# Two heads on the two 64-row halves of TensorE's array, for second attention's scores and for all row maxima

**Profile.** How to read it: one execution, slowest core, us unless ns; L and a number is a source line. 1 busy time by engine, 2 the same in 40 slices (tenths; PEclk the granted TensorE clock), 3 DMA queues, 4 the chain that set the end, 5 groups by cost and what they waited for, 6 DMA issues and landing times.

```text
span 334.1 us, 6676 instructions; the slowest of 8 cores (330.8 to 334.1 us)
## 1 busy us (share of the span) xinstructions
PE 294.1 (88%) x1602; PEld 187.7 (56%) x1602; DVE 235.2 (70%) x426; ACT 155.9 (47%) x307; POOL 154.6 (46%) x219
## 2 busy tenths in 40 slices
PE   4639999989999999989899987888999999999950
PEld 4538887758686775755565462553444545454340
DVE  5474797768999689759466746957778879764153
ACT  2324333421353036353352355546576675776912
POOL 7774449547467779999979933100000000000014
PEclk9996999999999999999999999959999999999995
DMA  5936778440610072413200022043200000000002
GB/s 127 283 82 159 174 171 207 116 94 2 144 49 1 14 177 64 105 25 73 57 0 3 4 72 57 8 97 89 64 2 2 4 0 1 3 2 3 0 0 63
DMA packets 15259, 21.68 MB, mean 65 GB/s; under 512 B 3244, under 2 KB 6764, under 8 KB 15224
## 3 DMA queue, kind: packets, MB, share of 16 engines
q1 hardware_dynamic: 15224, 21.27, 26.6%
HBM read 3.81 MB, written 0.52 MB: 13 GB/s over the span
## 4 chain that ended last, share of the span: by engine, by line
PE 62%; DVE 9%; issue 8%; SPq 7%; POOL 6%; DMA 4%; ACT 3%; DVEq 0%; POOLq 0%; ACTq 0%
PE ring L966 9%; PE ring L1073 8%; PE attn L982 8%; SPq L850 6%; PE ring L1010 6%; PE attn L956 5%; PE ring L1022 5%; PE ring L936 4%; PE ring L937 3%; PE ring L1044 2%; DMA x<-x_dram 2%; PE ring L999 2%; PE ring L1055 2%; PE ring L1026 2%; POOL probs L1262 2%
## 5 line engine op out<-in xcount | busy, mean ns | idle before, releaser
L1132 ACT ACTIVATE probs<-ring 128x512 f32<-128x512 f32 (+1 forms) x208 | 107.6, 589 | 75.6 <-PE ring L966 26.5
L1513 DVE TENSOR_REDUCE mx<-ring 128x1 fp32r<-128x512 f32 x128 | 79.7, 682 | 29.1 <-PE ring L1073 28.9
L1262 POOL TENSOR_TENSOR probs<-probs 128x256 f32<-128x256 f32 (+2 forms) x64 | 58.2, 925 | 12.9 <-ACT probs L1132 9.6
L1301 POOL TENSOR_SCALAR var<-moments 128x4 f32<-128x4 f32 x10 | 2.3, 234 | 127.5 <-DVE moments L1397 127.1
L1458 DVE TENSOR_REDUCE mx<-ring 128x1 f32<-128x512 f32 x64 | 33.6, 579 | 6.2 <-PE ring L1022 6.1
L1280 POOL TENSOR_TENSOR rqk<-rtmp 128x256 f32<-128x256 f32 x32 | 26.0, 821 | 22.8 <-DVE rtmp L1435 20.6
L982 PE MATMUL attn<-probs,v 128*32 128x512 f32 x256 | 34.1, 604 | 2.3 <-ACT probs L1132 2.3
L956 PE MATMUL attn<-probs,v 128*64 128x512 f32 (+3 forms) x192 | 34.9, 495 | 0.0
L1473 DVE RECIPROCAL ot<-ring 128x256 f32<-128x256 f32 x16 | 27.3, 1735 | 7.5 <-PE ring L1037 7.4
L1435 DVE TENSOR_TENSOR rtmp<-ring,rope 128x512 f32<-128x512 f32 x32 | 21.8, 686 | 11.0 <-PE ring L1010 9.8
L936 PE MATMUL ring<-steps,k 128*128 128x512 f32 (+2 forms) x64 | 23.7, 370 | 0.1
(11 more groups left out here) (133 smaller groups left out, 545.9 us busy)
## 6 DMA issues: line engine op xcount, KB each, us to landing
steps<-hilo SPq DMA_DIRECT2D x24, 256.0 KB, 3.4
steps<-hilo SPq DMA_DIRECT2D x24, 128.0 KB, 3.4
k<-hilo SPq DMA_DIRECT2D x8, 256.0 KB, 3.8
steps<-hilo SPq DMA_DIRECT2D x32, 64.0 KB, 2.0
rope<-rope_in_dram SPq DMA_DIRECT2D x2, 512.0 KB, 8.9
k<-hilo SPq DMA_DIRECT2D x8, 128.0 KB, 3.4
k<-hilo SPq DMA_DIRECT2D x16, 64.0 KB, 2.0
qs<-hilo SPq DMA_DIRECT2D x16, 64.0 KB, 2.0
```

Of the source, the lines that this page charges most:

```text
L1132: nc.scalar.activation(probs[:, SLOT_OF[u], c0:c1], bank_of(item)[:, c0:c1], ACT.Exp, scale=SCALE1 if item[0] == "unit1" else SCALE2).then ...
L1262: add(a[:, q0:], a[:, q0:], probs[:, SLOT_OF[u], c0:c0 + HALF - q0], ALU.add).then_inc(sum_done, 1)
L1513: last = V.tensor_reduce(mx2[:, a, b, HT * h + qb:HT * h + qb + 1], m[:, :], AX_X, ALU.max)
```

**Timings so far.**

- time, median of 3 (lowest, highest): 337.06 us (335.41, 337.07)
- the profiled execution: 336.91 us, its span on the slowest core 334.1 us
- busy in the span: PE 294.1 us (88%), PEld 187.7, DVE 235.2 (70%), ACT 155.9 (47%), POOL 154.6 (46%)
- chain that ended last, by engine: PE 62%, DVE 9%, issue 8%, SPq 7%, POOL 6%, DMA 4%, ACT 3%
- the same by line: L966 9%, L1073 8%, L982 8%, L850 (stack copies of second attention) 6%, L1010 5%, L956 5%, L1022 5%
- mean granted clock of TensorE, all cores: 0.942 to 0.967

**Task.**

```python
def attn1(x):                       # 8 heads of 64, causal
    q, k = rope(x @ Wq.T), rope(x @ Wk.T); v = x @ Wv.T
    scores = where(causal, einsum('bhqd,bhkd->bhqk', q, k) * 64 ** -0.5, -inf)
    return concat_heads(softmax(scores) @ v) @ Wo.T

def ffn(x):                         # 8 heads of 16, not causal, 4 experts by position
    for e in range(4):              # expert e: 256 tokens, the first 128 >> e features
        xm = (layernorm(x[:, 256*e:256*e+256]) * norm_w + norm_b)[..., :128 >> e]
        q[e], k[e], v[e] = (xm @ w[:, :128 >> e].T + b for each of q, k, v)
    o = softmax(q @ k.T * 128 ** -0.5) @ v
    return concat(pad(o_e[..., :m] @ o_w[:m, :m] + o_b[:m]) + x_e for each e)

x = x + layernorm(attn1(layernorm(x)))
x = x + layernorm(ffn(layernorm(x)))
```

**Patch.**

- In second attention a head's stack is 48 rows (three products of parts, without low times low) and one row for each half's maxima. Heads 0 and 1 of a group of four lie on partitions 0 to 63, heads 2 and 3 on 64 to 127, and the score and maxima matmuls read 48 to 50 rows of their half.
- In first attention the odd head's stack is turned over (high parts on partitions 64 to 127), and the maxima matmul reads only 64 rows, the products of high parts. The scores still read 128 rows.
- Heads that lie on opposite halves follow each other in the lists, and the scheduler gives the second of a pair a large priority (`boost_of`).
- The stacks have no zero rows: the 32 memsets of `clear` go. A copy of a head's stack moves 32 and 16 rows where it moved 32 and 32. The rows of ones become 6 small copies (`mark2`), and each row of maxima goes by two copies in place of one. The stacks of second attention lie elsewhere in the same buffers.
- The masks are made by ScalarE; the mask of the maxima is the keys' mask as the weights against an identity between zeros.
- `TIME`, `PULL`, `SLACK`, `RESERVED` and `STAY` have other values, so the order is another on every engine (the tables of `PULL` are left out below).

```diff
-TERMS = 4 * D2
+TERMS = 3 * D2
...
+PAIRED = (0, 2, 1, 3)
+UNITS2 = [("unit2", a, b, g, kb, h) for a, b, g in BLOCKS2 for kb in range(HT) for h in PAIRED]
...
-    return [("max1", n, h, qb, b) for h in range(2) for qb in range(HT) for b in range(half_of(n) + 1)] + [("top1", n)]
+    return [("max1", n, h, qb, b) for qb in range(HT) for b in range(half_of(n) + 1) for h in range(2)] + [("top1", n)]
...
-    return [("max2", a, b, h, qb) for h in range(4 * g, 4 * g + 4) for qb in range(HT)] + [("top2", a, b, g)]
+    return [("max2", a, b, 4 * g + h, qb) for r in range(2) for qb in range(HT) for h in (r, r + 2)] + [("top2", a, b, g)]
...
+def side_of(item):
+
+    if (item[0] == "max1" and not item[2]) or (item[0] == "max2" and item[3] % 4 < 2) or (item[0] == "unit2" and item[5] < 2):
+        return 2
+    return int(item[0][:4] != "unit")
+
+
+def boost_of(item):
+
+    return 0.0 if side_of(item) == 2 or item[0] not in ("max1", "max2", "unit2") else 1000.0
...
-                    side = p[0][0][:4] != "unit"
                     open_banks = sorted(bank_free)
-                    start = max(start, open_banks[RESERVED if side else 0])
+                    start = max(start, open_banks[(0, RESERVED, max(RESERVED, 1))[side_of(p[0])]])
                 turned = e == "P" and mode_of(p[0]) != mode
-                key = (start, STAY * turned - behind[p])
+                key = (start, STAY * turned - behind[p] - (boost_of(p[0]) if e == "P" else 0.0))
...
-SLACK, RESERVED, STAY = 0.91, 0, 484.1
+SLACK, RESERVED, STAY = 1.36, 1, 322.0
...
-        qmask = sb("qmask", [P, 3 * P], F32R)
-        identr = sb("identr", [P, P], F32R)
+        ipad = sb("ipad", [P, 3 * P], F32R)
+        identr = ipad[:, P:2 * P]
         parts = sb("parts", [P, 2])
         ones = sb("ones", [P, D1])
-        zero = sb("zero", [P, 1])
+        zero = sb("zero", [P, H2 * HALF // P // 2])
...
-        ks = [k0[:, 0:H1 // 2].rearrange("p h x t -> p (h x) t"),
-              steps[:, 0:H2 * HALF].rearrange("p (h t) -> p h t", t=HALF)]
-        qs = [qs0[:], steps[:, H2 * HALF:2 * H2 * HALF].rearrange("p (h t) -> p h t", t=HALF)]
+
+        ks = [k0[:, 2 * c:2 * c + 2].rearrange("p h x t -> p (h x) t") for c in range(2)]
+        qs = [qs0[:, 4 * c:4 * c + 4] for c in range(2)]
...
+        def lane(h):
+            return slice(D1 * h, D1 * h + D1)
+
+        def place_of(h):
+
+            return 64 * (h % 4 // 2), h // 4 * 2 + h % 2
...
                     if w == "q":
                         dst = qq[:, n % NQ, h].bitcast(F32)
-                        sp.dma_start(dst[0:D1], src[rows, 0:1, :].to_broadcast([D1, 2, HALF])).then_inc(done, 16)
-                        sp.dma_start(dst[D1:P, 0, :], src[rows, 1, :]).then_inc(done, 16)
+                        sp.dma_start(dst[rows], src[rows, 0:1, :].to_broadcast([D1, 2, HALF])).then_inc(done, 16)
+                        sp.dma_start(dst[other, 0, :], src[rows, 1, :]).then_inc(done, 16)
                     else:
                         dst = keys(n, h, c).bitcast(F32)
-                        sp.dma_start(dst[0:D1], src[rows, :, :]).then_inc(done, 16)
-                        sp.dma_start(dst[D1:P, 0, :], src[rows, 0, :]).then_inc(done, 16)
+                        sp.dma_start(dst[rows], src[rows, :, :]).then_inc(done, 16)
+                        sp.dma_start(dst[other, 0, :], src[rows, 0, :]).then_inc(done, 16)
...
-                sp.wait_ge(cleared, after("cleared", ("clear", w, c)))
+                if w == "k":
+
+                    sp.wait_ge(s_ready, first_unit(PAIRS + c + 1))
+                else:
+
+                    sp.wait_ge(m_ready, after_all("m_ready", [ROTS[-1]] + values(0) + values(1)))
...
-                    for k in range(2):
-                        part = 1 if w == "q" else k
-                        sp.dma_start(dst[2 * D2 * k:2 * D2 * k + 2 * D2, 4 * g + h, :], src[rows, part, :])\
-                            .then_inc(stacked2[c, w, g], 16)
+                    row, at = place_of(4 * g + h)
+                    sp.dma_start(dst[row:row + 2 * D2, at, :], src[rows, int(w == "q"), :]).then_inc(stacked2[c, w, g], 16)
+                    once = slice(rows.start, rows.start + D2)
+                    sp.dma_start(dst[row + 2 * D2:row + TERMS, at, :], src[once, int(w == "k"), :])\
+                        .then_inc(stacked2[c, w, g], 16)
 
...
+                if k == "mark2":
+
+                    c = item[1]
+                    sp.wait_ge(const_done, CONSTS)
+                    sp.wait_ge(s_ready, first_unit(PAIRS + c + 1))
+                    for side in range(2):
+                        for b in range(c + 1):
+                            row = 64 * side + TERMS + b
+                            sp.dma_start(ks[c][row:row + 1].bitcast(F32), (ones if b == c else zero)[:, 0:zero.shape[1]])\
+                                .then_inc(ones_placed[c], 16)
...
-                    row = TERMS + 32 * b
-                    sp.dma_start(qs[a][row:row + 1, 4 * g:4 * g + 4, :].bitcast(F32),
-                                 mrow2[:, TOPS2.index(item) % 2, :].bitcast(F32)).then_inc(maxrow2[a, b, g], 16)
+                    for side in range(2):
+                        row = 64 * side + TERMS + b
+                        sp.dma_start(qs[a][row:row + 1, 2 * g:2 * g + 2, :].bitcast(F32),
+                                     mrow2[2 * HT * side:2 * HT * side + 2 * HT, TOPS2.index(item) % 2, :].bitcast(F32))\
+                            .then_inc(maxrow2[a, b, g], 16)
...
-                mm(s[:, :], ks[b][:, 4 * g + h, kb * P:(kb + 1) * P], qs[a][:, 4 * g + h, :],
+                    pe.wait_ge(ones_placed[b], MARKED2[b])
+                row, at = place_of(4 * g + h)
+                rows = slice(row, row + TERMS + b + 1)
+                mm(s[:, :], ks[b][rows, at, kb * P:(kb + 1) * P], qs[a][rows, at, :],
                    start=True, stop=True).then_inc(s_ready, 1)
...
-                    last = mm(m[:, 0:multiplied], qq[:, n % NQ, h, 0, qb * P:(qb + 1) * P],
-                              keys(n, h, b)[:, 0, 0:multiplied], start=True, stop=True)
+                    last = mm(m[:, 0:multiplied], qq[lane(h), n % NQ, h, 0, qb * P:(qb + 1) * P],
+                              keys(n, h, b)[lane(h), 0, 0:multiplied], start=True, stop=True)
                     if b == c:
                         at = multiplied - w
-                        last = mm(m[:, multiplied - 2 * P:multiplied], identr[:], qmask[:, at:at + 2 * P],
+                        last = mm(m[:, multiplied - 2 * P:multiplied], kmask[:, P:2 * P], ipad[:, at:at + 2 * P],
                                   start=False, stop=True, skip_group_check=True)
...
-                    last = mm(m[:, :], qs[a][:, h, qb * P:(qb + 1) * P], ks[b][:, h, :], start=True, stop=True)
+
+                    row, at = place_of(h)
+                    rows = slice(row, row + TERMS)
+                    last = mm(m[:, :], qs[a][rows, at, qb * P:(qb + 1) * P], ks[b][rows, at, :], start=True, stop=True)
...
+                if k == "masks":
+                    act.wait_ge(mask_loaded, 16)
+                    act.wait_ge(ident_loaded, 16)
+                    act.wait_ge(masks_zeroed, 2)
+                    nc.scalar.copy(identr, ident[:])
+                    nc.scalar.copy(kmask[:, P:2 * P], mask32[:]).then_inc(evac_done, 1)
+                    return
...
-            def clear(item):
-
-                _, w, c = item
-                if w == "k" or c:
-
-                    pool.wait_ge(s_ready, first_unit(STEPS if c else PAIRS + PAIRS // 2))
-                if (w, c) == ("q", 0):
-
-                    pool.wait_ge(m_ready, max(after("m_ready", i) for i in [ROTS[-1]] + values(0) + values(1)))
-                x = (qs if w == "q" else ks)[c]
-                for h in range(H2):
-                    nc.gpsimd.memset(x[:, h].bitcast(F32), 0.0).then_inc(cleared, 1)
...
-                if k == "masks":
-                    dve.wait_ge(mask_loaded, 16)
-                    dve.wait_ge(ident_loaded, 16)
-                    dve.wait_ge(masks_zeroed, 2)
-                    V.tensor_copy(identr[:], ident[:])
-                    V.tensor_copy(kmask[:, P:2 * P], mask32[:]).then_inc(link, 1)
-                    ch.wait()
-                    V.tensor_scalar(mask32[:], mask32[:], -1.0, MASKED, ALU.mult, ALU.add).then_inc(link, 1)
-                    ch.wait()
-                    last = V.scalar_tensor_tensor(out=qmask[:, P:2 * P], in0=ident[:], scalar=-MASKED, in1=mask32[:],
-                                                  op0=ALU.mult, op1=ALU.add)
```

More of the change, by code:

```diff
@@ L81 @@
 BLOCKS2 = [(a, b, g) for a in range(2) for b in range(2) for g in range(GROUPS)]
-UNITS2 = [("unit2", a, b, g, kb, h) for a, b, g in BLOCKS2 for kb in range(HT) for h in range(4)]
+PAIRED = (0, 2, 1, 3)
+UNITS2 = [("unit2", a, b, g, kb, h) for a, b, g in BLOCKS2 for kb in range(HT) for h in PAIRED]
 UNITS = UNITS1 + UNITS2
@@ L180 @@
```

(117 more changed lines are left out.)

26 lines of the change are left out of this document (8 added, 18 removed), and 55 rows, old and new, of tables (PATH, PULL).

**Outcome.** Change in run time: +10.3%.

The kernel takes 370.55 us (median of 4; 366.64 to 371.86) where the one before took 336.67 us (335.41 to 337.07): the ratio is 1.1025, 95% interval 1.0955 to 1.1096. Times are medians of all executions; ratios leave out the slow ones, in which one die lags the other at a lower granted clock or the time is over 1.5% above the lowest. The profiled execution has a span of 370.1 us on its slowest core.

What follows compares the result with a forecast made beforehand. TensorE was taken to bound the kernel where the change acts. Savings of 20 us in second and 3 us in first attention, not all coming back, gave 14.5 us off 337, so 322.5 us, range 313 to 333 us.

Steps and rivals of the forecast that it cites:

- TensorE bounds the kernel: From 230 to 290 us, where the change acts, TensorE is busy 59.18 of 60 us, VectorE 49.90, ScalarE 39.61.
- Two halves work at once, 0.15 us a matmul instead of 0.23: Second attention's score and maxima matmuls on the two 64-row halves overlap, at 0.15 us each where starts were 0.23 apart.
- 20 us of TensorE's time, most of which comes back: Second attention: 256 matmuls save 0.08 us each; VectorE becomes the next limit, so 60 us shrink to 50 or 51.
- First attention gains 3 us: First attention's maxima: 32 blocks without a mask matmul between the heads save 0.08 us each, 3 us in all.
- The other side would be no overlap, 341 us, with one more fall of the clock: Halves do not overlap, nothing is saved; new order, extra copies and a lower clock give 341 us; chance of slower 0.07.
- The clears and copies lie off the path: Clearing memsets leave GpSimd, idle from 230 to 290 us, so save nothing; the middle keeps its number of copies.

**Why the prediction was wrong.**

The prediction was 322.5 us, faster with a chance of 0.88. The kernel took 370.55 us, 1.1025 times the time before (1.0955 to 1.1096).

**The main cause is switching TensorE between 64 and 128 rows in first attention.** There each diagonal block's maxima matmul reads 64 rows and its mask 128, among scores and projections of 128 rows. With only those maxima put back on 128 rows the changed kernel took 341.64 us, 28.9 us less, and first attention ended 24 us earlier. Such a switch costs 0.19 us: a maxima matmul and its mask, 256 columns each, make three steps of 0.21, 0.31 and 0.22 us where 0.12 each would do, and the mask's own duration goes from 280 to 385 ns. There are 158 switches in first attention where there were none, 30 us at that price, and on core 3 its last weighted sum starts at 201.1 us where it was 183.9 (and 177.4 in the new order with these maxima on 128 rows). The same edit in the kernel before, without any pairing, took 369.25 us (363.37 to 371.20) instead of 336.7. Putting the mask on 64 rows as well, which makes more work half-height but takes the switches from 158 to 80, brought 347.97 us (344.11 to 352.29). So in first attention the switches are what costs, more than the half height itself. A smaller part is the clock, which with these maxima on 64 rows also falls within first attention: for 7 to 20 us, depending on the core, where it never did before. The Trainium skill, "TensorEngine Tiling (Array Packing)", Key Properties, says "Changing tiling mode (not just tile) drains the TensorE". The runs agree that such a change costs time, 0.19 us for a switch between 64 and 128 rows here.

**The second cause is the clock in second attention.** TensorE's granted clock falls to 0.50, 1.2 GHz, in the middle of second attention, where the small projections of the second half run, in every version. With 128-row matmuls after it the low level lasts 7 to 14 us; with 64-row ones in pairs it lasted 24 to 82 us in all, differently on each core, on some with a short return between, and the slowest core sets the time (spans 351.6 to 370.1 us). The changed kernel with second attention on 128 rows took 358.50 us, 12 us less although no pair overlaps. The same step on top of first attention's maxima on 128 rows led from 341.64 to 332.87 us, 8.8 us less. With 64 rows on one half and no pairs, and first attention's maxima on 128 rows, it took 389.87 us (378.24 to 391.26), where the same kernel on 128 rows took 332.87; one core is busy 20.00 of 20 us in three windows one after another and stays at 0.50. What about the half height keeps the clock low stays open: with it come switches between these matmuls and the 128-row weighted sums, and no run separates the two. The Trainium skill, "TensorE: Matmul & The Clock Gate", in What's actually happening, ties the clock to how busy the engine has been. This trace does not bear that out by the busy share of the records: 100% of it did not bring the level back while the matmuls used half of the rows.

Step by step:

- *TensorE bounds the kernel.* Right for what is lost on it: its share of the chain that ended last went from 62 to 80%. What is saved on it did not come back, as the third step shows.
- *Two halves work at once, 0.15 us a matmul instead of 0.23.* Right, and better than that: four score matmuls start 0.11 us apart.
- *So 20 us of TensorE's time, most of which comes back (60 us of second attention shrink to 50 or 51).* Wrong even at full clock. From 240 to 300 us, both at clock 1.00, the kernel with pairs (first attention on 128 rows, core 5) and the one with 128 rows everywhere (core 3) have these busy times (stretch, its length, then busy us and count for TensorE, its weight loads, VectorE, ScalarE, GpSimd, then the clock):

```profile
240.00:300.00 60.00, 51.91 (x318) 21.81 (x321) 47.88 (x84) 42.04 (x87) 0.00 (x0) 1.00 0.01 2
```

```profile
240.00:300.00 60.00, 59.57 (x308) 29.56 (x309) 45.93 (x81) 40.89 (x83) 0.00 (x0) 1.00 0.01 2
```

  TensorE is relieved of 7.7 us and ScalarE does 87 pieces of work instead of 83, 5% more: the order hands the time over to waits on VectorE and ScalarE, neither of which is full (47.9 and 42.0 of 60). Over all of second attention nothing was left: with first attention on 128 rows, its weighted sums take 121.6 to 124.5 us from first to last with pairs on seven cores, and 130.5 on the eighth, and 121.4 to 122.0 us on 128 rows. Whether the six banks or the order of the list ends these waits was not tried.
- *First attention gains 3 us.* This is the step that failed most. It saw that the mask of 128 rows stands between the two heads and took that for a missing gain; it priced no switch. Putting these maxima back on 128 rows gave 28.9 us, 24 of them by the end of first attention.
- *The other side would be no overlap, 341 us, with one more fall of the clock.* The overlap came, so this was not what happened. The clock was named, but as one more short fall, and not as a fall that half-height work is slow to end.
- *The clears and copies lie off the path.* Nothing speaks against it: with 128-row matmuls everywhere the new order, copies and masks together took 332.87 us, 3.8 us less than before. Their shares were not measured apart.

The four versions add up nearly: 332.87 us, plus 25.6 with first attention's maxima alone on 64 rows (358.50), plus 8.8 with second attention alone (341.64), plus 37.7 with both (370.55), 3.3 more than the two alone.

**What to carry to other kernels.**

Price a change of the array's shape by its switches: count where neighbours on TensorE use different row counts, and take 0.19 us for each when the surrounding work is dense; put half-height matmuls in long runs, masks included, or leave them at full height. After a place where the clock falls, full-height matmuls brought it back soonest; to run them there and half-height ones later is an idea that no run here tried. Compare the cores: a span that follows the granted clock core by core is a clock problem. Before TensorE's time is counted as won, look at how much the engines behind it do in a window at full clock.

**What the runs showed of the hardware that was not expected.**

- A busy TensorE can stay at 1.2 GHz: with 64-row matmuls of 512 columns and the 32-column weighted sums between them, core 1 was at 0.50 from 225 to 305 us with 80 of 80 us busy to within 0.04. After 225 us, once the level is back, the 128-row version with everything else the same is at 1.00 to 305 us.
- With half-height work the level sometimes holds once it is back, and sometimes not. Core 4 of the changed kernel is at 1.00 from 260 to 320 us with TensorE busy 26 of each 30 us; core 7 of the same execution was at 1.00 from 260 to 265 us and at the low level again until about 310. The low level lasted 24 us in all on one core and 82 on another.
- The clock also falls where TensorE never pauses: with first attention's maxima on 64 rows in the kernel before, core 3 was at 0.50 from 175 to 190 us with TensorE busy 15 of 15 us. On 128 rows no core fell there.
- Weight loads of the two halves do not queue: each lasts 183 ns, four of them take 0.30 us together where four of 128 rows took 0.77, and matmuls in pairs start 0.11 us apart.
- Going from 64 to 128 rows and back costs 0.38 us in all whether the mask between is 64 or 128 rows high.
